# State-space and gated feed-forward kernel on eight cores: order of the first tiles' statistics, bias products and transposes

**Trace summary.** How to read it: one execution, slowest core, us unless ns; L and a number is a source line. 1 busy time by engine, 2 the same in 40 slices (tenths; PEclk the granted TensorE clock), 3 DMA queues, 4 the chain that set the end, 5 groups by cost and what they waited for, 6 DMA issues and landing times.

```text
span 190.1 us, 2697 instructions; the slowest of 8 cores (188.9 to 190.1 us)
## 1 busy us (share of the span) xinstructions
PE 181.0 (95%) x990; PEld 103.9 (55%) x990; DVE 129.1 (68%) x326; ACT 78.5 (41%) x128; POOL 26.0 (14%) x73
## 2 busy tenths in 40 slices
PE   7999999999999999999999999999999999999930
PEld 7886878565456744454446555544444444445830
DVE  2479699995399969848996445468899542332890
ACT  3128759767897511134537544621211211323100
POOL 1336350011000064400000000011300000000140
PEclk9999999999999999999999999999999999999997
DMA  6999999996000000000000000000000000000012
GB/s 125 317 317 233 299 326 306 355 322 228 0 3 0 0 0 0 5 0 0 0 0 0 3 0 0 0 3 28 28 28 28 0 5 0 0 0 0 5 60 60
DMA packets 3908, 14.67 MB, mean 77 GB/s; under 512 B 561, under 2 KB 1585, under 8 KB 2482
## 3 DMA queue, kind: packets, MB, share of 16 engines
q1 hardware_dynamic: 3888, 14.44, 24.3%
q10 hardware_dynamic: 2, 0.00, 0.0%
HBM read 13.39 MB, written 1.05 MB: 76 GB/s over the span
## 4 chain that ended last, share of the span: by engine, by line
PE 90%; DVE 5%; issue 1%; POOL 1%; POOLq 0%; DVEq 0%
PE ffn L406 32%; PE ffn L407 32%; PE down L522 3%; PE attn L414 2%; PE attn L406 2%; PE down L434 2%; PE down L407 2%; PE attn L407 2%; PE down L406 2%; DVE stats L755 2%; PE down L512 2%; PE down L513 2%; PE attn L422 1%; PE down L422 1%; PE ffn L428 1%
## 5 line engine op out<-in xcount | busy, mean ns | idle before, releaser
L406 PE MATMUL ffn<-h_op,w_f 128*128 128x512 f16 x224 | 84.9, 379 | 0.0
L407 PE MATMUL ffn<-h_op,w_f 128*128 128x512 f16 x224 | 84.9, 379 | 0.0
L682 ACT ACTIVATE full<-ffn,mix_scale 128x512 f32<-128x512 f32 x28 | 19.2, 687 | 69.0 <-PE ffn L407 69.0
L868 DVE TENSOR_SCALAR h_op<-full 128x512 f16<-128x512 f32 x32 | 13.6, 425 | 34.0 <-ACT full L682 33.8
L407 PEld LDWEIGHTS ffn<-h_op,w_f 128*128 128x128 f16 x224 | 21.9, 98 | 26.1
L406 PEld LDWEIGHTS ffn<-h_op,w_f 128*128 128x128 f16 x224 | 21.9, 98 | 25.9
L772 DVE SCALAR_TENSOR_TENSOR h_op<-full,h_op 128x512 f16<-128x512 f32 (+1 forms) x56 | 34.3, 612 | 1.3
L406 PE MATMUL ffn<-x_op,w_f 128*128 128x256 f16 (+1 forms) x96 | 26.5, 308 | 0.0
L407 PE MATMUL ffn<-x_op,w_f 128*128 128x256 f16 (+1 forms) x96 | 26.5, 308 | 0.0
L355 POOL TENSOR_TENSOR var_plus<-mean_var,eps 128x1 f32<-128x1 f32 x26 | 5.5, 213 | 148.3 <-DVE mean_var L757 148.1
L840 DVE SCALAR_TENSOR_TENSOR full<-ffn,gate_scale,full 128x256 f32<-128x256 f32 (+1 forms) x24 | 13.7, 571 | 9.9 <-ACT full L658 9.6
(11 more groups left out here) (101 smaller groups left out, 201.7 us busy)
## 6 DMA issues: line engine op xcount, KB each, us to landing
w_f<-w_dram SPq DMA_DIRECT2D x5, 1024.0 KB, 31.8
h_op<-w_dram SPq DMA_DIRECT2D x4, 1024.0 KB, 12.1
w_spare<-w_dram SPq DMA_DIRECT2D x2, 1024.0 KB, 22.0
x_io<-x_dram SPq DMA_DIRECT2D x4, 256.0 KB, 4.5
out_dram<-x_io SPq DMA_DIRECT2D x8, 128.0 KB, 1.9
bw_sb<-bw_dram SPq DMA_DIRECT2D x2, 256.0 KB, 5.6
rows_sb<-rows_dram SPq DMA_DIRECT2D x1, 256.0 KB, 16.3
cols_sb<-cols_dram SPq DMA_DIRECT2D x1, 17.0 KB, 5.4
```

What stands on the lines that cost most here:

```text
L406: pe.matmul(bank, w, hi(op)[:, k, cols], start=start, stop=False)
L407: return pe.matmul(bank, w, lo(op)[:, k, cols], start=False, stop=stop)
L682: act.activation(full[n % UNIT_BUFS][:, :], mix_bank(t, n)[:, :], ACT.Gelu, scale=mix_scale[:, layer, c:c + 1]).then_inc(gelu_done, 1)
L868: dve.tensor_scalar(hi(op)[part], full[n % UNIT_BUFS][:, :], 2.0 ** power, None, ALU.mult).then_inc(g_hi, 1)
```

**Old kernel.**

| what | value |
|---|---|
| time, median of 3 | 192.06 us (191.93 to 192.42) |
| the profiled execution's own time | 191.91 us |
| its span, slowest core | 190.1 us (cores 188.9 to 190.1) |
| granted TensorE clock, mean of each core | 0.988 to 0.996 |
| TensorE busy | 181.0 us, 95% |
| VectorE busy | 129.1 us, 68% |
| ScalarE busy | 78.5 us, 41% |
| GpSimd busy | 26.0 us, 14% |
| chain that ended last | TensorE 90%, VectorE 5% |

**Reference program.**

```python
# x: 16 x 512 x 256 fp32; layernorm without weights; A, B, W, b: state-space layer
u = einsum('bld,nd->bln', layernorm(x), B)
h = scan over the sequence: h[l] = A * h[l-1] + u[l]
x = x + layernorm(einsum('bln,on->blo', h, W) + b)
# feed-forward: ternary weights, 256 -> 1024 -> 1024 -> 1024 -> 256, a scale for each output
g = silu(lin(layernorm(x), w1)) * lin(layernorm(x), w2)
g = gelu(lin(g, h1)); g = gelu(lin(g, h2))
x = x + layernorm(lin(g, w3))
```

**Change tried.** The second tile's first statistics are placed ahead of the normalising of the first tile's second half, and that half's statistics stay ahead of both; the load of the second tile's first half is issued two places earlier. The ten products of the third warming group are gone, and the double-width bias product on `down[0]` stands there. For this, the second drive part of the first half of t0 uses `ffn[2]`. The transposes of the second half of t0 come ahead of its first readout, and the readouts of the first two blocks are one loop. Both drive parts of the first half of t1 are computed together, into the two halves of `ffn[3]`, ahead of the transposes for the feed-forward layer, and one ScalarE copy takes both to `state`, behind the first `turn2_hi`.

```diff
--- before.py
+++ after.py
@@ -239,7 +239,9 @@
         def drive_bank(t, h, c):
 
             if t.par and h == 0:
-                return (ffn[3], attn[0])[c][:, 0:HL]
+                return ffn[3][:, c * HL:(c + 1) * HL]
+            if c and h == 0:
+                return ffn[2][:, 0:HL]
             return (attn, down)[c][h][:, 0:HL]
 
         def y_bank(t, j):
@@ -263,7 +265,7 @@
         UP_CHECKS = {11: 0, 12: 1}
         MIX_CHECKS = ({3: 2, 4: 3, 11: 4, 12: 5, 13: 6, 14: 7}, {4: 8, 5: 9, 6: 10})
 
-        WARM = (26, 18, 10)
+        WARM = (26, 18)
 
         def both_passes(eng, one_pass):
 
@@ -299,9 +301,9 @@
                     load_x(t0, 0)
                     load_x(t0, 1)
                     sp.dma_start(bw_sb[:, 0, :, :], bw[:, 0, :, :]).then_inc(b_loaded, 16)
+                    load_x(t1, 0)
                     sp.dma_start(cols_sb[:, :], cols).then_inc(cols_loaded, 16)
                     sp.dma_start(bw_sb[:, 1, :, :], bw[:, 1, :, :]).then_inc(w_out_loaded, 16)
-                    load_x(t1, 0)
                     load_w(0)
                     load_w(1)
                     load_w(2)
@@ -440,7 +442,7 @@
                 def up(t, i):
                     if t.par == 0:
                         if i == 1:
-                            pe.wait_ge(drive_copied, KD * exact + 1)
+                            pe.wait_ge(drive_copied, exact + 1)
                         if i % KH == 0:
                             pe.wait_ge(x_split, half_no(t, i // KH))
                         if i >= 4:
@@ -487,9 +489,6 @@
                     mm.then_inc(mix_done, 1)
 
                 def head_mixes(t, k):
-                    if k == 0:
-
-                        pe.wait_ge(drive_copied, KD * exact + KD)
 
                     pe.wait_ge(h0_split, h0_no(t, k))
                     if not exact:
@@ -533,22 +532,21 @@
                     bias(ffn[j], 1)
                 keep_warm(down[1], WARM[1])
                 turn(attn[0], normed, t0, 0, turn1_done, ln1_out)
-                keep_warm(down[1], WARM[2])
+                bias(down[0], 2)
                 if not exact:
                     pe.wait_ge(b_loaded, 16)
                 for c in range(KD):
                     drive(t0, 0, c)
+                turn(attn[1], normed, t0, 1, turn1_done, ln1_out)
                 if not exact:
                     pe.wait_ge(w_out_loaded, 16)
-                readout(t0, 0, (0,))
-                turn(attn[1], normed, t0, 1, turn1_done, ln1_out)
-                readout(t0, 0, (1,))
-                readout(t0, 1, range(KD))
+                for j in range(J // 2):
+                    readout(t0, j, range(KD))
                 turn(turn1_bank(t1, 0), proj, t1, 0, turn1_done, ln1_out)
                 for c in range(KD):
                     drive(t0, 1, c)
-                bias(down[0], 2)
-                drive(t1, 0, 0)
+                for c in range(KD):
+                    drive(t1, 0, c)
                 turn(attn[0], normed, t0, 0, turn2_done, ln2_out)
                 for j in blocks_of(1):
                     readout(t0, j, range(KD))
@@ -558,7 +556,6 @@
                     pe.wait_ge(w_cast, CASTS_UP)
                 for i in range(UP_STEPS[0]):
                     if i == SECOND_HALF:
-                        drive(t1, 0, 1)
                         turn(attn[1], normed, t0, 1, turn2_done, ln2_out)
                     up(t0, i)
                     if i >= KH + LAG:
@@ -641,11 +638,12 @@
                     act.activation(hi(x_op)[:, :, half_cols(h)], attn[h][:, :].rearrange("p (k n) -> p k n", k=KD),
                                    ACT.Copy, scale=2.0 ** A_X).then_inc(x_hi, 1)
 
-                def drive_copy(c):
-
-                    act.wait_ge(drive_done, KD * (half_no(t1, 0) - 1) + c + 1)
-                    act.wait_ge(state_ready, KD * (half_no(t0, 1) - 1) + c + 1)
-                    act.activation(state[:, c, 0:HL], drive_bank(t1, 0, c), ACT.Copy).then_inc(drive_copied, 1)
+                def drive_copy():
+
+                    act.wait_ge(drive_done, KD * half_no(t1, 0))
+                    act.wait_ge(state_ready, KD * half_no(t0, 1))
+                    act.activation(state[:, :, 0:HL], ffn[3][:, :].rearrange("p (k n) -> p k n", k=KD),
+                                   ACT.Copy).then_inc(drive_copied, 1)
 
                 def silu(t, i):
                     c, _, cols = up_part(t, i)
@@ -703,8 +701,8 @@
                 if not exact:
                     for n in range(CASTS_UP // 2, CASTS_UP):
                         cast_w(n)
-                drive_copy(0)
                 turn2_hi(t0, 0)
+                drive_copy()
                 if not exact:
                     cast_w(CASTS_UP)
                     cast_w(CASTS_UP + 1)
@@ -712,7 +710,6 @@
                 for i in range(UP_STEPS[0]):
                     up(t0, i)
                     if i == SECOND_HALF - 1:
-                        drive_copy(1)
                         turn2_hi(t0, 1)
                     for c in UP_CASTS.get(i, ()):
                         if not exact:
@@ -790,7 +787,7 @@
 
                         dve.wait_ge(state_ready, no - KD)
                     if t.par and h == 0:
-                        dve.wait_ge(drive_copied, KD * exact + c + 1)
+                        dve.wait_ge(drive_copied, exact + 1)
                     else:
                         dve.wait_ge(drive_done, no)
                     dve.tensor_tensor_scan(state[:, c, half_cols(h)], a_sb[:, c:c + 1].to_broadcast([P, HL]),
@@ -902,13 +899,16 @@
                 if not exact:
                     dve.memset(warm[:, :], 1.0).then_inc(warm_made, 1)
                     dve.memset(bad[:, :], 0.0).then_inc(bad_zeroed, 1)
-                for h in range(2):
-                    for j in blocks_of(h):
-                        ln1_stats(t0, j)
-                    for j in blocks_of(h):
-                        ln1(t0, j)
+                for j in blocks_of(0):
+                    ln1_stats(t0, j)
+                for j in blocks_of(0):
+                    ln1(t0, j)
+                for j in blocks_of(1):
+                    ln1_stats(t0, j)
                 for j in blocks_of(0):
                     ln1_stats(t1, j)
+                for j in blocks_of(1):
+                    ln1(t0, j)
                 if not exact:
                     dve.wait_ge(cols_loaded, 16)
                 scan(t0, 0, 0)
```

**After the run.** Slower: a run takes 1.2% more time than it did.

| what | before | after |
|---|---|---|
| time, median of 5 | 192.06 us (191.93 to 192.42) | 194.33 us (194.13 to 194.52) |
| ratio | | 1.0115 (95%: 1.010 to 1.013) |
| the profiled execution's own time | 191.91 us | 194.32 us |
| spans of the eight cores | 188.9 to 190.1 us | 187.5 to 192.4 us |
| TensorE busy, slowest core | 181.0 us | 183.1 us |

The account below looks back on a forecast made before the run. Ahead of 33.8 us an alternating TensorE-VectorE chain sets the end; behind it TensorE is full. It summed 192.06 + 0.4 - 0.3 - 0.17 to about 192.0 us, range 191.4 to 193.9.

Parts of the forecast that it names:

- 0.4 us of delay: Opening: the bias pair, about 2.0 us (perhaps 1.6) in place of 1.07 us of warming products, makes the drives 0.4 us later.
- 0.3 us won by the earlier transposes: Opening: transposes ahead of the readout take 0.3 us out of the way of the first output block VectorE awaits.
- strongest rival: Opening: one-row bias products delay the clock's rise some 3 us, costing about 1.7 us: 193.7 us; chance of slower 0.39.
- The sum: Whole kernel: 192.06 + 0.4 - 0.3 - 0.17, about 192.0 us.
- 0.17 us from the ScalarE copy: Near 28.4 us: ScalarE loses a 0.37 us copy ahead of the split VectorE awaited for 0.17 us; 0.17 us won.
- The statistics on VectorE: VectorE's statistics move from one idle time into another; scans wait for TensorE either way, so no gain was counted.
- the pair taken from its old place and the drive moved forward: Bias pair's old place and moved drive: TensorE is freed, but VectorE has no gap there, so nothing is won.

**Why the prediction was wrong.**

**The measured outcome, 194.33 us against 192.06 us (ratio 1.0115), has one cause: the one-row bias pair in place of the ten full-row warming products keeps TensorE at its lower level (1.2 GHz) some microseconds longer on part of the cores, and the slowest core sets the time.** With that exchange alone made in the kernel before, the ratio was 1.0115 too (1.0084 to 1.0146). With it alone undone in the changed kernel, the ratio was 0.998 (0.9965 to 0.9994). With 19 full-row products, as long as the pair at that level, it was 0.999.

**The step that failed.** The prediction took the rise of the clock to come within or soon behind the pair, made that 0.4 us of delay, and set it against 0.3 us won by the earlier transposes. The 0.4 us was small even by its own figures: a pair of 1.6 to 2.0 us in place of 1.07 us of warming products is a delay of 0.5 to 0.9 us. On the late cores 0, 2 and 6 the pair took 2.00 us and the clock did not rise behind it. On core 6 the two drives took 2.00 and 1.71 us, where core 5 before had 1.08 and 0.86 us, and the transposes behind them 0.85 us instead of 0.44 us, so that the first statistics of an output block began at 16.93 us. The prediction had named this mechanism as its strongest rival, with the hint that one-row products at 3.94 us had not brought the clock up although TensorE had no gap. It gave the rival too little weight and too low a price, 193.7 us: it supposed a rise 3 us late. In the kernel before, on core 5, the rise came in the first drive, which started at 9.90 us and took 1.08 us; on core 6 after, it came in the readout that started at 15.40 us, some 6 us later.

**One core was read, and eight count.** The sum was built on core 5. The clock does not rise at the same moment on all cores: before, the first statistics of an output block began between 13.16 and 14.23 us, and after, between 12.00 and 16.94 us. The loss can be followed on the cores where this first block came latest. The first two rows are of the kernel before, core 2 (timeline of VectorE):

```profile
14.23 0.43 DVE L755 BATCH_NORM_STATS2 stats<-ffn 128x6 f32<-128x256 f32 x1 [0.18 <-PE ffn L434]
...
185.72 0.48 DVE L897 SCALAR_TENSOR_TENSOR x_io<-proj,rstd,x_mid 128x256 f32<-128x256 f32 x1 [0.22 <-POOL rstd L358]
```

These are of the kernel after, core 6:

```profile
16.93 0.43 DVE L752 BATCH_NORM_STATS2 stats<-ffn 128x6 f32<-128x256 f32 x1 [1.03 <-PE ffn L436]
...
188.14 0.48 DVE L894 SCALAR_TENSOR_TENSOR x_io<-proj,rstd,x_mid 128x256 f32<-128x256 f32 x1 [0.22 <-POOL rstd L360]
```

The first block comes 2.70 us later (16.93 - 14.23) and the last result 2.42 us later (188.14 - 185.72). The way from the first block to the last result shrank from 171.49 to 171.21 us, by 0.28 us: that is what the rest of the change wins behind the first block. This way is nearly the same on every core, 171.46 to 171.49 us on all eight before and 171.18 to 171.21 us on seven after, so what differs between cores is the opening. The median time grew by 2.27 us. That it comes so close to 2.42 us is in part luck, since the stretch from the last result to the end of the span differs from core to core, and the longest span before was not core 2's. It was core 5's, with the first block at 13.50 us and 4.6 us behind its last result, against 3.8 us on core 6 after: there the first block comes 3.43 us later and the span grows by 2.3 us.

**What of that was forecast.** The prediction expected 0.17 us from the ScalarE copy that no longer stands ahead of the split that VectorE awaits. The trace after shows VectorE without that wait, and 0.28 us in all. It expected 0.3 us from transposes ahead of the readout. This term was too large: on core 3 after, where the clock rose within the pair, 1.51 us pass from the end of the drives to the first statistics (12.10 to 13.61 us), against 1.66 us on core 5 before (11.84 to 13.50 us). That is about 0.15 us, as VectorE's wait for the first block shrank from 0.31 us to 0.16 us and did not vanish.

**The statistics on VectorE.** The prediction put their new order at nothing, since the scans wait for TensorE either way. They do wait where the clock rises late, 0.36 us on core 5 before and 2.78 us on core 0 after. But before, on cores 0 and 7, the scans followed VectorE's own work without a gap, and TensorE's readout waited for them, by 1.61 and 0.74 us. There VectorE was the late one. In that execution those cores were not the slowest, so what the new order is worth on them did not show in the time.

**A term that came out by cancelling.** The prediction said that the pair taken from its old place and the drive moved forward free TensorE, and that nothing is won since VectorE is without a gap there. Nothing was won: from the first output block to VectorE's first split, 6.41 us passed on core 5 before and on core 6 after. But the two moves work against each other. The drive moved forward now stands ahead of the transposes, and with the pair put back at its old place they start later: the same way took 7.07 us (13.16 to 20.23 us), and the way to the last result 171.81 us (13.16 to 184.97 us), 0.6 us longer than with the pair moved ahead. So in the new order the pair's old place does cost time, which a reading of the old order does not show. That the kernel with the pair put back is still 0.2% faster than the kernel before would then have to come from its opening, which no run took apart.

**What stays open.** A better place for the pair, behind the rise of the clock but off the path, was not tried. Whether its single row or its two wide products keep the clock from rising was not separated: nine full-row fp32 products, in 18 records of 128 columns, let the clock rise, at a ratio of 1.004.

**What to carry to other kernels.**

Work that keeps TensorE's queue full did not by itself bring the clock up here. Before exchanging warming products for useful ones, look at whether the useful ones have the same shape (the rows of the array that they fill, and their width), and make the exchange alone in the old kernel first. Price a delayed rise by all that then runs at the lower level, drives and transposes included: here that was up to the readout. Read every core of the trace, since on eight cores the time belongs to the latest. One-row work is safer behind the rise than in the opening.

**What the runs showed of the hardware.**

- One-row fp32 products, 2.0 us of them, in the opening delayed the rise of TensorE's clock on some cores from the first drives (about 10 to 12 us before) to the readout behind 15.2 us (cores 0, 2 and 6 after), although TensorE had no gap. Full-row fp16 products of the same length did not, and neither did full-row fp32 products, which took 2.17 to 3.54 us.
- The clock can still rise while one-row products run: four of them at 3.87 us took 1.13 us on core 0 before and 2.07 us on the seven others, and on core 1 after the pair took 1.38 us.
- A gap can take the clock back. On core 4 after, TensorE waited 1.04 us for VectorE, and the granted clock was 0.50 from 8 to 12 us. Four cores of the other runs, with waits of 0.99 to 1.38 us there, lost it too. On core 0 before, a wait of 0.61 us at the same place did not: the next products ran at the upper level (ten warming products in 0.72 us, against 1.27 us on core 5).
- The delay strikes other cores in each execution: after the change, two to four of eight cores had spans of 191 us or more, and which ones changed every time. The Trainium skill, page "TensorE: Matmul & The Clock Gate", section "Part 1: The HAM clock gate (the "warmup" mystery)", says that the activity monitor's window runs freely and is not reset when a kernel starts, so that the point of the rise varies by about 500 ns from run to run. The trace agrees that the point varies, though by far more than that: eight cores with the same queue rose anywhere from the first bias products near 4 us (core 7) to the readout between 15.4 and 16.9 us (core 6).
- The granted clock in the records does not show the lower level of the start. For core 6 after, the stretch from 8 to 12 us and that from 12 to 16 us are both listed at 1.00, while the same four transposes took 0.85 us there and 0.44 us later. It does show the level after a fall, as the 0.50 of core 4 in the same execution. Until the first rise, durations of equal products are the reading to trust:

```profile
8.00:12.00 4.00, 4.00 (x9) 1.00 1.00 343
12.00:16.00 4.00, 4.00 (x12) 1.00 1.01 326
```

These rows are of core 6. The columns are the stretch in us, its length, TensorE's busy time and count, the granted clock, the DMA share and GB/s.
